# A mixture-of-experts router: the two best experts by Max and MaxIndex, their bookkeeping on another engine

## The diff under test

VectorE finds the best scores of each sub-block with Max and their numbers with MaxIndex. The one-hot rows, the selection, the weights and the copy of the expert's number are computed by GpSimd (`choose`, at step 15), as are the sums on the variances (`roots`) and the slots (`place`, at step 3 of the block after). ScalarE adds the 1 of the sigmoid and writes the token numbers. The positions on TensorE are made at step 15 instead of 13, read by ScalarE at step 0 of the next block, and the scatter starts at step 4 instead of 1. In the part behind the last block the positions stay at step 13.

```diff
 PE_STEPS
-                    13: ([("N", 2, -1)], [("P", 0, -1), ("U", 4, -1)]),
+                    13: ([("N", 2, -1)], [("U", 4, -1)]),
-                    15: ([], [("N", 4, -1), ("U", 6, -1)])}
+                    15: ([], [("N", 4, -1), ("P", 0, -1), ("U", 6, -1)])}
 GpSimd
             def roots(k):
                 pool.wait_ge(v_ready, k + 1)
+                nc.gpsimd.tensor_scalar(spread[:, 0, 1], mv[:, :, 1], 1e-5, None, ALU.add)
+                link.done(nc.gpsimd.tensor_scalar(spread[:, 1, 1], mv[:, :, 1], 1e-5, 1e-8, ALU.add, ALU.mult)).wait()
+                link.done(nc.gpsimd.tensor_tensor(spread[:, 0, 0], spread[:, 1, 1], mv[:, :, 1], ALU.add)).wait()
...
+            def choose(k):
+                pool.wait_ge(best_ready, k + 1)
+                after(pool, scattered, SCATTERS * k)
+                link.done(nc.gpsimd.tensor_copy(chosen[:], best_no[:, :, 0:TOPK]))
+                link.done(nc.gpsimd.tensor_tensor(wsum[:, 0], best[:, :, 0], best[:, :, 1], ALU.add)).wait()
+                numbers = chosen[:].rearrange("p s j -> p j s").unsqueeze(3).broadcast_to([P, TOPK, NSUB, E])
+                experts = exp_no.rearrange("p (s e) -> p s e", s=NSUB).unsqueeze(1).broadcast_to([P, TOPK, NSUB, E])
+                link.done(nc.gpsimd.tensor_tensor(top[:, 0:TOPK], experts, numbers, ALU.subtract))
+                link.done(nc.gpsimd.tensor_scalar(wsum[:, 1], wsum[:, 0], 1e-6, None, ALU.add)).wait()
+                link.done(nc.gpsimd.tensor_scalar(top[:, 0:TOPK], top[:, 0:TOPK], 0.0, None, ALU.is_equal)).wait()
+                nc.gpsimd.tensor_tensor(top[:, TOPK], top[:, 0], top[:, 1], ALU.add).then_inc(sel_ready, 1)
+                link.done(nc.gpsimd.tensor_tensor(wsum[:, 2], wsum[:, 1], less_one[:], ALU.pow)).wait()
+                nc.gpsimd.tensor_tensor(xrow[:, k % 2, :, D:D + 2], best[:, :, 0:TOPK],
+                                        wsum[:, 2].unsqueeze(2).broadcast_to([P, NSUB, TOPK]), ALU.mult)
+                nc.gpsimd.tensor_copy(xrow[:, k % 2, :, D + 3], chosen[:, :, 0])
+
+            def place(k):
+                evacuated(pool, k, ("P", 0))
+                slots = pk[:, 2 * SE:3 * SE].rearrange("p (s e) -> p s e", s=NSUB)
+                link.done(nc.gpsimd.tensor_tensor(pick[:], top[:, 0:TOPK],
+                                                  slots.unsqueeze(1).broadcast_to([P, TOPK, NSUB, E]), ALU.mult)).wait()
+                for w in (4, 2, 1):
+                    link.done(nc.gpsimd.tensor_tensor(pick[:, :, :, 0:w], pick[:, :, :, 0:w], pick[:, :, :, w:2 * w],
+                                                      ALU.add)).wait()
+                nc.gpsimd.tensor_copy(slots_now[:], pick[:, :, :, 0]).then_inc(rows_ready, 1)
...
-            SCATTER_AT = {1: 0, 2: 1, 5: 2, 8: 3}
+            SCATTER_AT = {4: 0, 5: 1, 6: 2, 8: 3}
...
+                    if k >= 2 and q == 3:
+                        place(k - 2)
+                    if k >= 1 and q == 15:
+                        choose(k - 1)
 ScalarE
+            def one_more(k):
+                evacuated(act, k, ("L", 0))
+                nc.scalar.activation(pk[:, 0:SE], pk[:, 0:SE], ACT.Copy, bias=1.0).then_inc(prob_ready, 1)
-                         (14, 1): [(read_slots, -1)], (14, 2): [(relu_up, -1, 4)],
+                         (0, 1): [(read_slots, -2)], (14, 2): [(relu_up, -1, 4)],
 VectorE
-            (the bodies of variances, prob_one, equal, greater, ties, beaten, ranks, chosen, tops,
-             pick_all, sums, slot_rows, score_sum, score_eps, score_inverse, weights, experts)
+            def best_scores(k):
                 link.wait()
+                for s in range(NSUB):
+                    link.done(nc.vector.max(out=best[:, s, :], in_=prob[:, s, :]))
+            def best_experts(k):
                 link.wait()
+                for s in range(NSUB):
+                    ins = nc.vector.max_index(out=best_no[:, s, :], in_max=best[:, s, :], in_values=prob[:, s, :])
+                ins.then_inc(best_ready, 1)
-                         (4, 2): [(moments, -1)], (4, 3): [(variances, -1)],
-                         (11, 0): [(part, -1) for part in (prob_one, prob_inverse, equal, greater, ties, beaten, ranks,
-                                                           chosen, tops)],
-                         (14, 0): [(part, -1) for part in (pick_all, sums, slot_rows, score_sum, score_eps, score_inverse,
-                                                           weights, experts)],
+                         (4, 2): [(moments, -1)],
+                         (11, 2): [(prob_inverse, -1)], (11, 3): [(best_scores, -1)], (12, 0): [(best_experts, -1)],
```

More of the change, by code:

```diff
@@ L135, in build @@
         ob = sb("ob", [P, 2, O])
-        cme = ob[:, 0, :].rearrange("p (s a b) -> p s a b", s=NSUB, a=E)
-        cmp = ob[:, 1, :].rearrange("p (s a b) -> p s a b", s=NSUB, a=E)
         sb2_s = sb("sb2_s", [1, O])
@@ L140, in build @@
         ones = sb("ones", [P, P])
-        lower = sb("lower", [P, E, E])
         rwT = sb("rwT", [P, DC, E])
@@ L147, in build @@
         base = pk[:, 3 * SE:3 * SE + E]
-        rank = sb("rank", [P, NSUB, E])
+        best = sb("best", [P, NSUB, E])
+        best_no = sb("best_no", [P, NSUB, E], U32)
+        chosen = sb("chosen", [P, NSUB, TOPK])
         top = sb("top", [P, TOPK + 1, NSUB, E])
-        pick = sb("pick", [P, 3, TOPK, SE])
-        picked = sb("picked", [P, 3, TOPK, NSUB])
+        pick = sb("pick", [P, TOPK, NSUB, E])
         slots_now = sb("slots_now", [P, TOPK, NSUB], U32)
@@ L159, in build @@
         less_half = sb("less_half", [P, NSUBS])
+        less_one = sb("less_one", [P, NSUB])
         nblk = sb("nblk", [P, E])
@@ L298, in build @@
         prob_ready = sem("prob_ready")
+        best_ready = sem("best_ready")
         sel_ready = sem("sel_ready")
@@ L362, in pe_step @@
                 parts = ([("I", CH + 2, 0)], [("I", CH + 3, 0)] + parts[0] + parts[1])
+            if k == NT:
+                parts = tuple([part for part in each if part[0] != "P"] for each in parts)
+                if n == 13:
+                    parts[1].insert(0, ("P", 0, NT - 1))
             return parts
@@ L411, in build @@
         W1_DMAS = 4
-        SETUP2 = 10
+        SETUP2 = 8
         PAIRS = HC // 2
@@ L425, in _ @@
                                     pattern=[[-1, P]], channel_multiplier=1).then_inc(s_const, 1)
-            nc.gpsimd.memset(lower[:], 1.0).then_inc(s_c2, 1)
             nc.gpsimd.memset(tri[:], 1.0).then_inc(s_c2, 1)
@@ L439, in _ @@
                            allow_small_or_imprecise_dtypes=True).then_inc(s_c2, 1)
-            pool.wait_ge(s_c2, 3)
-            nc.gpsimd.affine_select(out=lower[:], in_=lower[:], compare_op=ALU.is_gt, fill=0.0, base=0,
-                                    pattern=[[1, E], [-1, E]], channel_multiplier=0).then_inc(s_c2, 1)
+            pool.wait_ge(s_c2, 1)
             nc.gpsimd.affine_select(out=tri[:], in_=tri[:], compare_op=ALU.is_gt, fill=0.0, base=0,
@@ L484, in roots @@
                 nc.gpsimd.tensor_tensor(nbias[:, 1], spread[:, 1, 0], spread[:, 2, 1], ALU.mult).then_inc(n1_ready, 1)
+            def choose(k):
[22 more added lines that the diff above has]
+                nc.gpsimd.tensor_copy(slots_now[:], pick[:, :, :, 0]).then_inc(rows_ready, 1)
             def scatter(k, part):
                 pool.wait_ge(rows_ready, k + 1)
+                pool.wait_ge(nrm_ready, 2 * k + 2)
                 settled(pool)
@@ L494, in scatter @@
                         in_=xrow[:, k % 2, s, :], in_offset=None).then_inc(scattered, 16)
-            SCATTER_AT = {1: 0, 2: 1, 5: 2, 8: 3}
+            SCATTER_AT = {4: 0, 5: 1, 6: 2, 8: 3}
             nc.gpsimd.memset(less_half[:], -0.5).then_inc(s_half, 1)
-            pool.wait_ge(s_half, 1)
+            nc.gpsimd.memset(less_one[:], -1.0).then_inc(s_half, 1)
+            pool.wait_ge(s_half, 2)
             pool.wait_ge(s_ms, 1)
@@ L521, in _ @@
             for k in (NT - 2, NT - 1):
+                place(k)
                 for part in range(TOPK * NSUB // 2):
@@ L527, in _ @@
                     roots(NT - 1)
+                    choose(NT - 1)
             def hand_out(i, par):
@@ L842, in normalize @@
                 act.wait_ge(nb_ready, k + 1)
+                if i == 0:
+                    nc.scalar.activation(xrow[:, k % 2, :, D + 2], tok[:], ACT.Copy, bias=float(k * TC))
                 for s in range(2 * i, 2 * i + 2):
@@ L883, in _ @@
                          (11, 0): [(dt_exp, 1, 0)], (11, 1): [(read_logits, -1), (dt_ln, 1, 0)],
-                         (11, 2): [(dt_one_plus, 1, 0)], (11, 3): [(dt_less_one, 1, 0), (relu_up, -1, 0)],
+                         (11, 2): [(one_more, -1), (dt_one_plus, 1, 0)], (11, 3): [(dt_less_one, 1, 0), (relu_up, -1, 0)],
                          (12, 0): [(relu_up, -1, 1)], (13, 0): [(relu_up, -1, 2)], (13, 2): [(relu_up, -1, 3)],
-                         (14, 1): [(read_slots, -1)], (14, 2): [(relu_up, -1, 4)],
```

(22 more changed lines are left out.)

## The program it belongs to

```python
x = layernorm(x + attn(x))                 # state-space block; scan over 1024 steps, 512 channels x 16 states
# feed-forward, hidden_states = x:
normed = hidden * rsqrt(mean(hidden**2) + 1e-08) * norm_weight
shared = relu(normed @ sw1 + sb1) @ sw2 + sb2
probs = sigmoid(flat @ router_w.T)         # (tokens, 8)
scores, idx = top_k(probs, 2)
w = scores / (sum(scores) + 1e-06)
comb[token, idx] += w
routed = sum_e comb[:, e] * (relu(flat @ ew1[e] + eb1[e]) @ ew2[e] + eb2[e])
x = layernorm(x + shared + routed)
```

## The kernel as it stood

| | |
|---|---|
| measured, 3 runs | median 1798.59 us, lowest 1792.32, highest 6562.68 |
| the profiled execution | 1795.9 us, its span 1794.1 us |
| mean granted TensorE clock | 0.902 |
| busy share of the span | PE 83%, DVE 71%, ACT 51%, POOL 51% |

### One profiled run, no edit

The page is one execution under the profiler, slowest core; times in us unless marked ns, Lnnn a source line. Parts: engine busy times, 40 slices in busy tenths (PEclk is TensorE's granted clock), DMA queues, the critical chain, the costliest instruction groups (busy, mean ns, idle before and its releaser), DMA issues.

```text
span 1794.1 us, 24462 instructions
## 1 busy us (share of the span) xinstructions
PE 1497.8 (83%) x6945; PEld 961.3 (54%) x6946; DVE 1278.8 (71%) x2177; ACT 906.6 (51%) x1762; POOL 912.9 (51%) x455
## 2 busy tenths in 40 slices
PE   7486788988888889898889748777999999999970
PEld 3131224425425425435425404567999999999970
DVE  3489999999999999999999999422333333333327
ACT  4477765776765776666676534212333333333324
POOL 1677778688688587697697694210111111111114
PEclk9698999898898897898898888898999999999995
DMA  5834554454454354353354350746555555555538
GB/s 150 220 86 97 137 119 106 106 131 106 100 137 106 100 137 105 90 146 99 89 143 104 81 146 1 236 138 215 176 179 180 189 184 176 179 177 187 188 110 269
DMA packets 136951, 252.14 MB, mean 141 GB/s; under 512 B 15313, under 2 KB 68418, under 8 KB 136754
## 3 DMA queue, kind: packets, MB, share of 16 engines
q1 hardware_dynamic: 130402, 233.49, 46.7%
q0 software_dynamic: 6480, 17.83, 2.7%
HBM read 205.76 MB, written 45.51 MB: 140 GB/s over the span
## 4 chain that ended last, share of the span: by engine, by line
PE 44%; DVE 37%; ACT 9%; issue 6%; DMA 2%; SPq 1%; POOL 1%; DVEq 0%; ACTq 0%; POOLq 0%
DVE psH L1063 21%; PE psP L1563 14%; PE psH L1552 14%; DVE big L1072 7%; PE psP L1393 3%; PE psP L1382 3%; PE psA L1472 2%; PE psP L1456 2%; ACT psH L912 2%; PE psA L1491 2%; PE psP L1411 1%; DVE wsum L1174 1%; PE psP L1540 1%; DMA xb<-rows_dram 1%; ACT L794 1%
## 5 line engine op out<-in xcount | busy, mean ns | idle before, releaser
L469 POOL TENSOR_TENSOR big<-big,B 128x2048 f32<-128x2048 f32 x128 | 578.1, 4523 | 214.1 <-PE psA L1491 129.5
L912 ACT ACTIVATE psH<-big,A_q 128x512 f32<-128x512 f32 x512 | 352.1, 691 | 210.8 <-DVE big L1072 187.2
L1072 DVE TENSOR_TENSOR big<-psH,C 128x512 f32<-128x512 f32 x512 | 343.6, 671 | 0.0
L1063 DVE TENSOR_TENSOR_SCAN psH<-psH,big 128x512 f32<-128x512 f32 x256 | 311.8, 1218 | 41.5 <-ACT psH L912 21.6
L1063 DVE TENSOR_TENSOR_SCAN psH<-psH,carry,big 128x512 f32<-128x512 f32 x256 | 326.8, 1277 | 5.1 <-ACT psH L912 5.1
L534 POOL DMA_INDIRECT con_dram<-eo,dest x71 | 68.1, 959 | 479.8 <-ACT eo L971 472.0
L1491 PE MATMUL psA<-big,gsum 128*32 128x512 f32 x1024 | 239.2, 672 | 87.3 <-DVE big L1072 87.3
L1552 PEld LDWEIGHTS psH<-nTb,ew_s 128*128 128x128 f32 x2272 | 266.0, 193 | 3.5
L1552 PE MATMUL psH<-nTb,ew_s 128*128 128x128 f32 x2272 | 266.3, 276 | 0.0
L1563 PE MATMUL psP<-big,hT 128*128 x1136 | 258.6, 381 | 1.0 <-DVE eb L1301 0.7
L1563 PEld LDWEIGHTS psP<-big,hT 128*128 128x128 f32 x1136 | 211.8, 191 | 27.4 <-issue 1.8
(11 more groups left out here) (173 smaller groups left out, 1580.2 us busy)
## 6 DMA issues: line engine op xcount, KB each, us to landing
ew_s<-in_L_ffn_ew_dram SPq DMA_DIRECT2D x71, 1024.0 KB, 4.9
big<-ud_dram SPq DMA_DIRECT2D x128, 512.0 KB, 8.7
ud_dram<-ud SPq DMA_DIRECT2D x32, 512.0 KB, 2.6
xb<-rows_dram SPq DMA_DIRECT2D x71, 130.0 KB, 2.1
B<-bc_dram SPq DMA_DIRECT2D x128, 64.0 KB, 3.2
C<-bc_dram SPq DMA_DIRECT2D x128, 64.0 KB, 2.8
big<-in_L_ffn_ew_dram SPq DMA_DIRECT2D x8, 1024.0 KB, 11.9
big<-con_dram SPq DMA_DIRECT2D x16, 512.0 KB, 8.8
```

Source lines behind the costliest of these rows:

```text
L469: nc.gpsimd.tensor_tensor(X[:, Q % NX], rep[:, g % 2, 1], B4[:, f:f + 1, :].broadcast_to([P, NR, TC]), ALU.mult).then_inc(bx_ready, 1)
L912: nc.scalar.activation(psH[:, r, :], rep[:, g % 2, 0, r, :], ACT.Exp, scale=A_q[:, c, r, f:f + 1]).then_inc(dA_ready, 1)
L1063: nc.vector.tensor_tensor_scan(psH[:, r, :], psH[:, r, :], X[:, Q % NX, r, :], start, ALU.mult, ALU.add).then_inc(scan_done, 1)
L1072: nc.vector.tensor_tensor(X[:, Q % NX, r, :], psH[:, r, :], C4[:, f, :], ALU.mult).then_inc(hc_ready, 1)
```

## Timing with the edit

Run time went down by 3.7%.

| | before | after |
|---|---|---|
| median | 1799.47 us | 1730.44 us (1726.61 to 1731.02, 4 runs) |
| span of the profiled execution | 1794.1 us | 1727.9 us |
| mean granted TensorE clock | 0.902 | 0.907 |
| from VectorE's first gate product (`res`) to its last, the running stage | 112.5 to 1138.5: 1026.0 us | 111.4 to 1070.8: 959.4 us |

The ratio is 0.9625, 95% interval 0.9592 to 0.9658: faster. The spans differ by 66.2 us, and the running stage alone by 66.6 us; what comes behind it takes 655.6 us before and 657.1 us after. One of the four executions of the kernel before took 6562.68 us and is left out of the ratio.

A forecast was written before the change was run, and what follows sets the result against it. The prediction took VectorE to bound the first stage: 1798.6 us minus 84 for work taken off it, plus 14 for frictions, gives 1728 us, between 1703 and 1762; faster by over 2% with 0.80.

The forecast's parts named there:

- VectorE sets the pace of the first stage: First stage, 130 us of a middle block: VectorE busy 125.2 us, so every instruction taken off it should shorten the stage.
- 84 us off VectorE: Choice, weights and variances: 13.8 us leave VectorE per block, 1.2 to 2.5 come; net 11.5 to 12.5, over seven blocks.
- the four large rows: Four VectorE rows with tiny tiles, 2.97, 2.07, 1.09 and 0.99 us per block, 7.1 in all, counted as saved.
- the frictions: GpSimd's added small instructions and TensorE near its limit in the shorter block: 2 us per block given back, 14 us.
- GpSimd, which the prediction suspected: GpSimd's choice ahead of the next block's first product, or TensorE, might be the real limit: 1785 us; within 2% 0.16.
- 97% of the shorter block: TensorE's 116.3 us per 130 us was to fill near 97% of the shorter block.
- The last block: The last block's choice, with idle engines around it: a few more handovers, some instructions fewer, effect zero.

## Afterwards

### Why the prediction was right, and what it had not seen

**The time.** 1728 us was forecast, 1730.4 us measured: 69.0 us less, where the sum had 84 off and 14 given back.

**VectorE sets the pace of the first stage: right.** All of the difference lies there: the stage went from 1026.0 to 959.4 us, the rest from 655.6 to 657.1. Five unused reductions added to the changed kernel (2.24 us in each of seven blocks, 15.7 us) made it 8.5 us slower by the ratios, with an uncertainty of some 7 us, and its stage 12.4 us longer, so VectorE paces it still, less tightly.

**84 us off VectorE: right as a total.** The prediction added up the durations of all rows that leave and took off Max and MaxIndex at 1.2 to 2.5 us per block, in seven blocks. Inside the stage, with its seven choices, VectorE's busy time fell by 82.2 us, over the whole program by 85.4. The durations of Max and MaxIndex add up to 1.5 us per block, and with their overlaps they occupy 1.0.

**What those durations are: not seen, and this is the main cause of the result.** The prediction treated the four large rows, 7.1 us of tiny tiles, as the price of their instructions. They were waits: VectorE's small instructions with two inputs in SBUF, and its casts and scalar additions, stood until GpSimd's running product of 4.5 us ended. A copy of eight numbers to the slots took 3.96 us and ended at 583.65 us, the product at 583.61; with GpSimd idle it takes 0.17 us. The four rows together take 0.85 us where nothing stands beside them. Adding one wait to GpSimd in the kernel before, so that its next products start only behind VectorE's batch of eight small instructions at step 14 (slots and weights), took that batch from 8.43 to 1.71 us in six blocks and the kernel from 1803.0 to 1761.3 us, ratio 0.9767 (0.9740 to 0.9793). With not one instruction moved, that is about 62% of the change's gain (0.0233 of 0.0375). The remaining 0.0142, some 26 us, goes with the instructions that are gone, the smaller waits at steps 4 and 11, and the later positions and scatter; the runs don't divide it by these. Against the kernel with the added wait, VectorE in the stage of the changed kernel is busy 44.2 us less (962.1 and 917.9) and idle 18.0 us more (23.5 and 41.5), which makes its 26.2 us: the frictions below fall on this second part. That the added wait and the change gain the same 40 us, and not two gains that would add, is argued from the batch being gone in the changed kernel; the two weren't combined.

The forecast came out because the change takes the whole batch away. Used for a part of it, the same sum fails: taking only the three largest rows off VectorE should by it have brought 43 us and brought 9.8 (ratio 0.9936, 0.9914 to 0.9959), since the sum of the two scores went from 0.87 to 4.00 us and the batch at step 14 stayed at 8.7 us, against 8.4 before.

The Trainium skill, "SBUF — State Buffer", section "Who interferes with whom", has the rule: a VectorE instruction with two SBUF inputs excludes a GpSimd instruction that reads SBUF, and a VectorE copy, cast or scalar operation in a two-port mode excludes any of GpSimd's, for a whole instruction; the one that comes second waits. The traces agree, 4.67 us for a two-input multiplication that takes 0.42 without a product beside it, 3.96 us for that cast of eight numbers (in which mode it ran, they don't show); and they agree where it says that a VectorE instruction with at most one SBUF input outside these modes doesn't contend: reductions (0.42 us) and reciprocals (0.18 and 0.35 us) never stretched. Five reciprocals added to the changed kernel at step 14 took 1.14 us inside one large product; with the work on the weights put back at the same place instead, its sum of two scores took 1.28 us, to the end of such a product. Max and the search of MaxIndex never stretched either.

**The frictions: 14 us forecast, 15.6 us measured, and in part not where they were put.** The waits of VectorE from 60 us, ahead of the running stage, to its end, before (60 to 1140 us) and after (60 to 1072 us), total, times, longest:

```profile
DVE psH L1063 <- ACT psH L912: 26.8, 22, 3.6
DVE psH L1063 <- POOL big L469: 19.7, 1, 19.7
```

```profile
DVE psH L1112 <- ACT psH L961: 45.5, 37, 3.6
DVE psH L1112 <- POOL big L470: 19.8, 1, 19.8
```

The waits for ScalarE's decays grew by 18.7 us. In the stage alone (from 112.5 and 111.4 us) VectorE is busy 82.2 us less and idle 15.6 us more (25.9 and 41.5), which makes the 66.6 us that the stage lost. So the forecast came within 3 us because both of its terms have nearly the measured size, 84 and 14 against 82.2 and 15.6, the second in part for other reasons than were given. GpSimd, which the prediction suspected, shows no wait of VectorE in the stage: the one wait for it lies ahead of the stage, 19.7 and 19.8 us, though its own work rose by 4.9 us per block (forecast 5 to 6 with waits). TensorE gave back a part by way of ScalarE, whose waits for TensorE's results grew from 65 to 113 us: with three quarters of the convolution's matmuls left out VectorE waited 11.6 us less and the stage was 10.7 us shorter, in the one execution that was profiled. But TensorE didn't come to 97% of the shorter block; in 900 us of the stage (100 to 1000 us) it is busy 794 us, 88%. The prediction took its window of 130 us for a block: a block takes 136 us before and 126 after, and the window was denser on TensorE (89%) than the stage (85% from 100 to 1000 us). A wait of the other kind shows in ScalarE's timeline of the kernel after:

```profile
883.95 1.91 ACT L838 ACTIVATE xs<-xs 128x2048 f32<-128x2048 f32 x1
...
885.88 1.28 ACT L834 ACT_TABLE_LOAD   x1
...
887.38 0.69 ACT L961 ACTIVATE psH<-big,A_q 128x512 f32<-128x512 f32 x1
...
888.10 1.23 DVE L1112 TENSOR_TENSOR_SCAN psH<-psH,big 128x512 f32<-128x512 f32 x1 [2.89 <-ACT psH L961]
```

The Silu of a whole block and the table load behind it take 3.2 us of ScalarE ahead of a decay, and VectorE, one quarter of `psH` behind, stands 2.9 us. Removing this wasn't tried.

**The last block: right.** Zero was forecast for the last block's choice; all that lies behind the stage grew by 1.5 us.

### What to carry to other kernels

A busy duration far above what the same instruction takes elsewhere in the trace (3.96 against 0.17 us) can be a wait, as it was here: lay the timelines of the other engines beside it and see whether both end together. Such a wait belongs to the overlap, so taking single instructions out of a batch hands it to the next one, while emptying the batch, or holding the long instruction back for the 2 us that the batch needs, removes it. Look for that one-wait remedy first: here it gave about 62% of what moving all the work gave.

### What the runs showed of the hardware that was not expected

- A batch of eight tiny VectorE instructions costs 1.7 us with GpSimd idle and 8.4 us on average beside its products; the mean of the product itself stays at 4.52 to 4.53 us either way (single ones 4.48 to 4.64).
- Where two products follow one another without a gap, one waiting VectorE instruction passes between them, and the next one of its kind waits for the second product: 3.36 and 3.96 us in one batch, 4.43 and 4.20 in another. Reductions and reciprocals pass beside the product.
- Max of 8 values takes 150 ns, the load of MaxIndex 72 and its search 159, beside GpSimd at work as without it.
- On GpSimd small arithmetic on 4 to 64 elements takes 0.19 to 0.38 us, but a power 1.04 us on 4 and 1.67 us on 8.
